# A graph layer that finds each node's first 25 neighbours: an earlier index search, and one mask of left-over nodes in place of two

## The chip, the cores and the metric

The kernel runs on one core of a Trainium2 chip. The metric is the device time of one execution in microseconds. TensorE (PE in the profile) multiplies matrices into PSUM, VectorE (DVE) and ScalarE (ACT) work on elements, GpSimd (POOL) issues the indirect DMAs, SyncE (SP) the direct ones.

## The reference

Eight graphs of 2048 nodes with 256 features. Each node takes the 25 of its neighbours with the lowest numbers, the largest value of each feature over them, a product with a weight, and a normalised residual. Cut to what matters:

```python
mask = A != 0
scores = jnp.where(mask, -jnp.arange(N), -inf)
vals, idx = jax.lax.top_k(scores, 25)
feats = jnp.where(valid[..., None], x[idx], -inf)
agg = feats.max(axis=2)
agg = jnp.where((degree <= 25)[..., None], jnp.maximum(agg, 0.0), agg)
h = jnp.concatenate([x, agg], axis=-1)
out = layernorm(x + relu(h @ W + b))
```

## The kernel before

A tile is 128 nodes; there are 128 tiles, 16 to a graph. A tile's 2048 possible neighbours are 16 blocks of 128. The work of a tile is spread over a pipeline of steps: in one step an engine works on tiles of several ages, named by their lag (now, one, two, three, up to eleven). There is no scheduler; each engine runs its own list of instructions in the written order, and semaphores order the engines against each other.

Tile "one": TensorE turns the sign of the adjacency (flip, two halves), ScalarE casts it to `mask` (masks), TensorE ranks the neighbours within pairs of blocks (rank_in_group, four groups of four blocks in two PSUM banks), and ScalarE turns each group's ranks into `code` (codes): 64 for the first neighbour of a pair of blocks, 63 for the second, lower for others, 0 for no neighbour. A group's bank is free for the next group once its code is done.

The first and second neighbour of each pair are picked by matrix product: `pick[0]` (ScalarE, first_picks, tile "two") and `pick[1]` (VectorE, second_picks, L586, tile "three") select rows of x in `picks`, as four chunks of four picks, into two PSUM buffers. Neighbours beyond the second of their pair are left over. To find them, VectorE makes `picked` (L580: -1 where the code is over 62.5), and TensorE sums for each pair of blocks `mask` and `picked` against `value_of` (word_sums, tile "two", 32 products a tile). VectorE takes the largest eight words of each half (top_words), merges them, and writes the ten row numbers `idx` (L824). GpSimd then issues ten gathers, one for each (gather, L389). These rows land in three groups of four, four and two, each with its own semaphore, in a buffer `rows` that has two halves and that ScalarE fills with zeros first (zero_rows, L893).

VectorE takes the maximum of the chunks and of the gathered rows for tile "three" in the same step: chunk 0 with rows 0 to 3 (first_chunk, L610), rows 4 to 7 into chunk 1 (meet, L603) and that into the rest (next_chunk, L616), rows 8 and 9 into chunk 2 (L603 with 512 elements) and that on (L616), then chunk 3 (halve, L629 and L630; finish, up to `agg`, L638). Each such step frees the chunk's PSUM buffer for TensorE, and agg frees `rows` for zero_rows of the tile after next. In VectorE's list the search for tile "two" and the chunks of tile "three" are interleaved.

Nodes whose first 25 these ten rows and the picks don't cover are put on a list, up to 128 for each graph, and handled again: their rows are fetched by 25 list gathers (L496), two in each of 13 of 16 steps, which stand ahead of the tile's own gathers on GpSimd. The list's maxima, products and normalisation are spread over the steps too. At the end stand the product with W, the statistics and the store, for tiles "eight" to "eleven".

On TensorE a step runs: picks chunk 0, word_sums, flip half 0, chunk 1, flip half 1, output, ranks 0 and 1, chunk 2, ranks 2 and 3, turn_h (the columns of tile "eight", which waits for the third code), the list's output where it is due, chunk 3. On ScalarE: zero_rows, masks, first_picks, codes, hT, the next sign, normalisation.

## Time and profile before

| | us |
|---|---|
| median of 3 runs | 2306.28 |
| lowest and highest | 2303.82, 2307.12 |
| the profiled execution | 2302.64 |
| its span, first to last instruction | 2301.0 |
| busy: TensorE, VectorE | 1926.5, 1928.8 |
| busy: GpSimd, ScalarE | 1647.6, 1519.4 |

The span is some 2 us shorter than the execution. Busy time leaves out waiting, register and semaphore instructions; a gather is busy on GpSimd while it is issued, and lands later. "Idle before" is the time that an engine stood still ahead of an instruction, with what ended it; "issue" is idle time for which the trace shows no releaser. A line is that of the program before; 128 tiles make the counts.

### The profile page before, as it was taken

What the parts mean: (1) busy time and instruction counts of PE and PEld (TensorE: products, weight loads), DVE (VectorE), ACT (ScalarE), POOL (GpSimd) and SP (SyncE); (2) the same over time, 40 slices, a digit from 0 to 9 for tenths busy, and PEclk for the clock granted to TensorE, in tenths of its full rate; (3) what the DMA queues carried; (4) which work ended last, traced back from release to release, by engine and by line L of the source; (5) the groups of instructions that cost most, each with busy time, mean ns of one, the idle gap of its engine ahead of it and who ended that gap; (6) DMA issues with size and microseconds to landing.
All of it is one profiled execution on the core that took longest, in us unless ns stands there. A gap on an engine that the chain in (4) does not pass through costs nothing.

```text
span 2301.0 us, 49407 instructions
## 1 busy us (share of the span) xinstructions
PE 1926.5 (84%) x17928; PEld 1743.3 (76%) x17928; DVE 1928.8 (84%) x4402; ACT 1519.4 (66%) x1810; POOL 1647.6 (72%) x1538
## 2 busy tenths in 40 slices
PE   5788988888888888888888898888888888888861
PEld 4687877787787877787878787778778777788851
DVE  5777878997889888997889988899889998898865
ACT  5666766767676776675766676677676776767620
POOL 5666666777767777777777777677776777777744
PEclk8999999999999999999999999999999999999985
DMA  5343343444434444434444444334444444443322
GB/s 169 100 135 115 121 133 126 131 150 132 159 123 135 154 127 145 145 128 133 152 129 138 148 131 154 125 128 153 134 141 141 132 139 141 131 142 121 116 69 69
DMA packets 146541, 304.56 MB, mean 132 GB/s; under 512 B 41519, under 2 KB 99684, under 8 KB 129015
## 3 DMA queue, kind: packets, MB, share of 16 engines
q1 hardware_dynamic: 73264, 185.23, 23.5%
q0 software_dynamic: 72960, 115.52, 17.3%
q8 instruction: 148, 2.42, 0.4%
q14 instruction: 169, 1.38, 0.2%
HBM read 371.85 MB, written 17.83 MB: 169 GB/s over the span
## 4 chain that ended last, share of the span: by engine, by line
POOL 54%; issue 26%; DVE 9%; DMA 7%; POOLq 2%; PE 1%; DVEq 0%; ACT 0%; SPq 0%
POOL rows L389 47%; DMA rows<-in_x_dram,idx 6%; POOL list_rows L496 6%; DVE ps_pick L603 3%; DVE rows L616 3%; PE ps_y L1105 1%; POOLq L400 1%; POOLq L408 1%; POOLq L409 1%; PE ps_pick L1059 0%; DMA list_rows<-in_x_dram 0%; DVE idx L824 0%; DVE most_in L822 0%; DVE absent L820 0%; POOL out_dram L507 0%
## 5 line engine op out<-in xcount | busy, mean ns | idle before, releaser
L389 POOL DMA_INDIRECT rows<-in_x_dram,idx x1280 | 1406.6, 1099 | 534.4 <-issue 387.3
L1059 PE MATMUL ps_pick<-xp,pick 128*128 128x256 f32 x8192 | 1091.6, 287 | 96.6 <-DVE rows L616 93.8
L1059 PEld LDWEIGHTS ps_pick<-xp,pick 128*128 128x128 f32 x8192 | 1007.7, 191 | 114.4 <-issue 95.3
L893 ACT ACTIVATE rows<-zeros 128x2560 f32<-128x2560 f32 x128 | 299.9, 2343 | 300.4 <-DVE agg L638 300.2
L603 DVE TENSOR_TENSOR ps_pick<-ps_pick,rows 128x1024 f32<-128x1024 f32 (+1 forms) x256 | 246.3, 962 | 180.1 <-DMA rows<-in_x_dram,idx 164.9
L871 ACT CAST mask<-ps_work 128x1024 f16<-128x1024 bf16 x256 | 256.4, 1002 | 151.6 <-PE ps_work L1005 151.3
L881 ACT ACTIVATE code<-ps_work 128x512 bf16<-128x512 f32 x512 | 277.5, 595 | 118.4 <-PE ps_work L1019 118.0
L616 DVE TENSOR_TENSOR rows<-ps_pick,rows 128x1024 f32<-128x1024 f32 x256 | 309.9, 1211 | 1.2 <-issue 0.5
L1005 PE MATMUL ps_work<-ident_h,sign_sb 128*128 128x128 bf16 x2048 | 158.1, 221 | 130.8 <-DVEq L799 122.5
L496 POOL DMA_INDIRECT list_rows<-in_x_dram,list_idx x200 | 201.2, 1006 | 89.7 <-issue 89.7
L1087 PE MATMUL ps_y<-w_sb,hT 128*128 128x256 f32 x1024 | 258.0, 397 | 0.0
L886 ACT ACTIVATE pick<-code,first_bias 128x2048 fp32r<-128x2048 bf16 x128 | 256.7, 2006 | 0.2 <-PE ps_pick L1059 0.2
L863 ACT ACTIVATE sign_sb<-adj_sb 128x2048 bf16<-128x2048 uint32 x128 | 245.1, 1914 | 5.9 <-DMA adj_sb<-in_adj_dram 5.9
L1005 PEld LDWEIGHTS ps_work<-ident_h,sign_sb 128*128 128x128 bf16 x2048 | 123.0, 98 | 149.8 <-issue 148.7
L610 DVE TENSOR_TENSOR rows<-ps_pick,rows 128x1024 f32<-128x1024 f32 x128 | 155.5, 1215 | 80.3 <-DMA rows<-in_x_dram,idx 80.0
L1087 PEld LDWEIGHTS ps_y<-w_sb,hT 128*128 128x128 f32 x1024 | 194.5, 200 | 24.3
L1017 PE MATMUL ps_work<-mask,rank_in 128*128 128x512 f16 x512 | 185.5, 386 | 8.6 <-ACT mask L871 6.2
L586 DVE TENSOR_SCALAR pick<-code 128x2048 fp32r<-128x2048 bf16 x128 | 164.4, 1284 | 8.1 <-issue 5.9
L1019 PEld LDWEIGHTS ps_work<-mask,less_h 128*128 128x128 f16 x1024 | 101.2, 99 | 77.0 <-issue 4.4
L1019 PE MATMUL ps_work<-mask,less_h 128*128 128x128 f16 x1024 | 142.0, 221 | 0.0
L1036 PE MATMUL ps_found<-value_of,mask 128*128 128x125 f16 x1024 | 132.8, 223 | 10.8 <-DVE picked L580 10.8
L1038 PE MATMUL ps_found<-value_of,picked 128*128 128x125 f16 x1024 | 131.4, 220 | 0.0
(132 smaller groups left out, 2631.9 us busy)
## 6 DMA issues: line engine op xcount, KB each, us to landing
adj_sb<-in_adj_dram SPq DMA_DIRECT2D x128, 1024.0 KB
rows<-in_x_dram,idx POOLq DMA_INDIRECT x1280, 2.4
x_sb<-in_x_dram SPq DMA_DIRECT2D x128, 128.0 KB
out_dram<-res SPq DMA_DIRECT2D x128, 128.0 KB
x_piece<-in_x_dram SPq DMA_DIRECT2D x56, 256.0 KB
list_rows<-in_x_dram,list_idx POOLq DMA_INDIRECT x200, 2.8
list_rows<-in_x_dram SPq DMA_DIRECT2D x1, 2048.0 KB, 10.5
w_sb<-in_L_gnn_W_dram SPq DMA_DIRECT2D x1, 512.0 KB, 11.2
```

The lines of the kernel that those rows point to most:

```text
L389: pool.indirect_dma_start(out=rows[:, b, k, :], out_offset=None, in_=x_rows, in_offset=bass.IndirectOffsetOnAxis(ap=idx[:, b, k:k + 1], ax ...
L496: pool.indirect_dma_start(out=list_rows[:, k, :], out_offset=None, in_=x_rows, in_offset=bass.IndirectOffsetOnAxis(ap=list_idx[:, k:k + 1] ...
L603: return free(dve.tensor_tensor(chunks[c][:, 0:k, :], chunks[c][:, 0:k, :], rows[:, three.p % 2, ROWS_OF[c].start:ROWS_OF[c].stop, :], ALU ...
L616: dve.tensor_tensor(far, chunks[c][:], far, ALU.max).then_inc(chunk_free[c], 1)
L863: act.activation(sign_sb[:], adj_sb[:].bitcast(U32), ACT.Sign, accum_out=degree[:, r:r + 1]).then_inc(sign_done, 1)
L871: act.copy(mask[:, 8 * h:8 * h + 8, :], ps_mask[h]).then_inc(mask_done[h], 1)
L881: act.activation(code[:, b, 4 * q:4 * q + 4, :], ps_group[q][:], ACT.Relu).then_inc(code_done[q], 1)
L886: act.activation(pick[0][:], code[:, two.p % 2, :, :], ACT.Relu, bias=first_bias[:, 0:1]).then_inc(pick_done[0], 1)
L893: act.activation(rows[:, two.p % 2, :, :].rearrange("p k c -> p (k c)"), zeros[:].broadcast_to((P, G * C)), ACT.Copy).then_inc(zeroed, 1)
L1005: last = pe.transpose(ps_mask[h][:, k, :], sign_sb[:, c * P:(c + 1) * P], ident_h[:])
L1059: last = pe.matmul(ps_pick[c % 2][:, o, :], pick[q][:, k, :], xp[:, three.half, k, part, :], start=(k == blocks[0] and part == 0), stop=(k ...
L1087: last = pe.matmul(ps_y[:], hT[:, c, :], w_sb[:, c, :], start=False, stop=(c == 2 * KC - 1))
```

## The change

The search for tile "two" runs to its end ahead of chunk 1 of tile "three" (chunk 0 stands inside it, behind the first merge), and `words_read` is signalled ahead of chunk 0. ScalarE writes, ahead of each code group, the square of the rank less 31.5 into `left`. VectorE replaces that in place by 1 where the square is under 31.5 x 31.5 - 31.5 = 960.75, that is for codes 1 to 62, else 0: the left-over nodes alone. TensorE multiplies `left` by `value_of`: 16 products a tile in place of 32. `left` has one buffer, so the first square waits for the word products of the tile before. `picked` is gone.

```diff
-MADE_FIRST = 11
-MADE = 30
+MADE_FIRST = 12
+MADE = 31
+MIDDLE = 31.5
-        picked = sb("picked", [P, KB, P], F16)
+        left = sb("left", [P, KB, P], BF16)
-            def picked_already(one):
+            def left_over(one):
                 done(dve, code_done[NQ - 1], one.t)
-                dve.tensor_scalar(picked[:], code[:, one.p % 2, :, :], CODE - L + 0.5, -1.0, ALU.is_gt,
-                                  ALU.mult).then_inc(picked_done, 1)
+                dve.tensor_scalar(left[:], left[:], MIDDLE * MIDDLE - MIDDLE, None, ALU.is_lt).then_inc(left_done, 1)
...
                     both = top_words(two, 1)
-                if three:
-                    first_chunk(three)
                 if two:
                     after(both)
                     dve.sem_inc(words_read, 1)
                     first = free(dve.max(out=most_in[:, 0:8], in_=most[:]))
                 if three:
-                    met = meet(three, 1)
+                    first_chunk(three)
...
-                if three:
-                    next_chunk(three, 1, met)
...
+                if three:
+                    next_chunk(three, 1, meet(three, 1))
                 list_work(g, p, half)
...
                 if one:
-                    picked_already(one)
+                    left_over(one)
...
                     done(act, pick_done[1], one.t, 2)
+                    done(act, words_sum, one.t, 1)
+                act.activation(left[:, 4 * q:4 * q + 4, :], ps_group[q][:], ACT.Square, bias=middle[:, 0:1])
                 act.activation(code[:, b, 4 * q:4 * q + 4, :], ps_group[q][:], ACT.Relu).then_inc(code_done[q], 1)
...
-                done(pe, picked_done, two.t)
+                done(pe, left_done, two.t)
...
-                    pe.matmul(ps_words[c // 8][:, c % 8 // 2, :], mask[:, c, :], value_of[:, c, :],
-                              start=(c % 2 == 0), stop=False)
-                    last = pe.matmul(ps_words[c // 8][:, c % 8 // 2, :], picked[:, c, :], value_of[:, c, :],
-                                     start=False, stop=(c % 2 == 1))
+                    last = pe.matmul(ps_words[c // 8][:, c % 8 // 2, :], left[:, c, :], value_of[:, c, :],
+                                     start=(c % 2 == 0), stop=(c % 2 == 1))
```

On VectorE in a step of the early stretch, from the second words to idx and the chunks behind it, before (the rows_in semaphores are the landings of the gathered rows, chunk_done those of TensorE's chunks):

```order
L592 MAX most<-ps_work 128x8
L610 TENSOR_TENSOR rows<-ps_pick,rows 128x1024 [waits rows_in0_0,chunk_done0]
L800 MAX most_in<-most 128x8 [waits dve_step]
L603 TENSOR_TENSOR ps_pick<-ps_pick,rows 128x1024 [waits rows_in0_1,chunk_done1]
L805 MATCH_REPLACE most_left<-most_in,most 128x16 [waits dve_step]
L616 TENSOR_TENSOR rows<-ps_pick,rows 128x1024 [waits dve_step,chunk_free0]
L813 MAX most_in<-most_left 128x8 [waits dve_step]
L820 TENSOR_SCALAR absent,n_absent<-most_in 128x10 [waits dve_step]
L822 TENSOR_SCALAR most_in<-most_in,node_end 128x10
L824 SCALAR_TENSOR_TENSOR idx<-absent,most_in 128x10 [waits dve_step]
L603 TENSOR_TENSOR ps_pick<-ps_pick,rows 128x512 [waits rows_in0_2,chunk_done2]
```

The same place in the changed program, whose lines differ by one to five:

```order
L593 MAX most<-ps_work 128x8
L799 MAX most_in<-most 128x8 [waits dve_step]
L611 TENSOR_TENSOR rows<-ps_pick,rows 128x1024 [waits rows_in0_0,chunk_done0]
L804 MATCH_REPLACE most_left<-most_in,most 128x16 [waits dve_step]
L810 MAX most_in<-most_left 128x8 [waits dve_step]
L817 TENSOR_SCALAR absent,n_absent<-most_in 128x10 [waits dve_step]
L819 TENSOR_SCALAR most_in<-most_in,node_end 128x10
L821 SCALAR_TENSOR_TENSOR idx<-absent,most_in 128x10 [waits dve_step]
L604 TENSOR_TENSOR ps_pick<-ps_pick,rows 128x1024 [waits rows_in0_1,chunk_done1]
L617 TENSOR_TENSOR rows<-ps_pick,rows 128x1024 [waits dve_step,chunk_free0]
L604 TENSOR_TENSOR ps_pick<-ps_pick,rows 128x512 [waits rows_in0_2,chunk_done2]
```

The two operations on chunk 1 moved from inside the search to behind idx, and the first merge moved ahead of chunk 0.

On ScalarE, from the first picks to the next sign, before:

```order
L886 ACTIVATE pick<-code,first_bias 128x2048 [waits code_done3,chunk_done1]
L881 ACTIVATE code<-ps_work 128x512 [waits pick_done1,code_sum0]
L881 ACTIVATE code<-ps_work 128x512 [waits code_sum1]
L881 ACTIVATE code<-ps_work 128x512 [waits code_sum2]
L881 ACTIVATE code<-ps_work 128x512 [waits code_sum3]
L863 ACTIVATE sign_sb,degree<-adj_sb 128x2048 [waits mask_t1,adj_in]
```

and in the changed program:

```order
L887 ACTIVATE pick<-code,first_bias 128x2048 [waits code_done3,chunk_done1]
L881 ACTIVATE left<-ps_work,middle 128x512 [waits words_sum,pick_done1,code_sum0]
L882 ACTIVATE code<-ps_work 128x512
L881 ACTIVATE left<-ps_work,middle 128x512 [waits code_sum1]
L882 ACTIVATE code<-ps_work 128x512
L881 ACTIVATE left<-ps_work,middle 128x512 [waits code_sum2]
L882 ACTIVATE code<-ps_work 128x512
L881 ACTIVATE left<-ps_work,middle 128x512 [waits code_sum3]
L882 ACTIVATE code<-ps_work 128x512
L862 ACTIVATE sign_sb,degree<-adj_sb 128x2048 [waits mask_t1,adj_in]
```

A square stands ahead of each code and takes over its waits; the first also waits for the word products.

## Rows read from the trace of the kernel before

**Rows 1.** The page, chain of work that ended last: shares of the span by engine.

```profile
POOL 54%; issue 26%; DVE 9%; DMA 7%; POOLq 2%; PE 1%; DVEq 0%; ACT 0%; SPq 0%
```

**Rows 2.** L586, 46 to 349 us and 349 to 2211: count, ns min/median/max, first and last start.

```profile
L586 DVE TENSOR_SCALAR pick<-code x18: 1208/1247/1466, 52.9 to 338.6; 128x2048 fp32r<-128x2048 bf16 x18
...
L586 DVE TENSOR_SCALAR pick<-code x109: 1206/1228/1467, 357.7 to 2199.7; 128x2048 fp32r<-128x2048 bf16 x109
```

**Rows 3.** L389: what ended GpSimd's idle time, then who waited for its rows (us, times).

```profile
  DVE idx L824: 146.2, 50
...
  DVE ps_pick L603: 164.9, 112
```

**Rows 4.** Timeline, GpSimd, 79 to 97 us: start, us, line (the eighth gather).

```profile
91.32 1.00 POOL L389 DMA_INDIRECT rows<-in_x_dram,idx  x1 [0.30 <-issue]
```

**Rows 5.** Timeline, VectorE, 79 to 97 us.

```profile
83.17 0.69 DVE L629 TENSOR_TENSOR rows<-ps_pick,rows 128x512 f32<-128x512 f32 x1
...
85.29 0.42 DVE L638 TENSOR_TENSOR agg<-ps_pick,rows 128x256 f32<-128x256 f32 x1
...
86.30 1.23 DVE L586 TENSOR_SCALAR pick<-code 128x2048 fp32r<-128x2048 bf16 x1
...
88.76 1.21 DVE L610 TENSOR_TENSOR rows<-ps_pick,rows 128x1024 f32<-128x1024 f32 x1
...
93.74 1.23 DVE L603 TENSOR_TENSOR ps_pick<-ps_pick,rows 128x1024 f32<-128x1024 f32 x1 [3.70 <-DMA rows<-in_x_dram,idx]
...
96.78 0.17 DVE L824 SCALAR_TENSOR_TENSOR idx<-absent,most_in 128x10 int32<-128x10 f32 x1
```

**Rows 6.** Groups by line, GpSimd, 46 to 349 us, then 349 to 2210.

```profile
L389 POOL DMA_INDIRECT rows<-in_x_dram,idx x180 | 193.8, 1077 | 108.2 <-DVE idx L824 58.8 <-issue 49.1 <-DVE list_row L697 0.3
...
L389 POOL DMA_INDIRECT rows<-in_x_dram,idx x1090 | 1201.9, 1103 | 410.4 <-issue 335.5 <-DVE idx L824 74.3 <-DVE again L684 0.6
L496 POOL DMA_INDIRECT list_rows<-in_x_dram,list_idx x172 | 173.0, 1006 | 54.5 <-issue 54.5
```

**Rows 7.** The page, busy us of engines, with share of the span and instructions.

```profile
PE 1926.5 (84%) x17928; PEld 1743.3 (76%) x17928; DVE 1928.8 (84%) x4402; ACT 1519.4 (66%) x1810; POOL 1647.6 (72%) x1538
```

**Rows 8.** Timeline, ScalarE, 79 to 97 us.

```profile
85.75 2.35 ACT L893 ACTIVATE rows<-zeros 128x2560 f32<-128x2560 f32 x1 [5.54 <-DVE agg L638]
...
92.65 1.08 ACT L881 ACTIVATE code<-ps_work 128x512 bf16<-128x512 f32 x2
93.91 1.08 ACT L881 ACTIVATE code<-ps_work 128x512 bf16<-128x512 f32 x2 [0.18 <-PE ps_work L1019]
```

**Rows 9.** Groups by line and shape, whole span: busy us, mean ns, idle before.

```profile
L881 ACT ACTIVATE code<-ps_work 128x512 bf16<-128x512 f32 x512 | 277.5, 595 | 118.4 <-PE ps_work L1019 118.0
...
L886 ACT ACTIVATE pick<-code,first_bias 128x2048 fp32r<-128x2048 bf16 x128 | 256.7, 2006 | 0.2 <-PE ps_pick L1059 0.2
L871 ACT CAST mask<-ps_work 128x1024 f16<-128x1024 bf16 x256 | 256.4, 1002 | 151.6 <-PE ps_work L1005 151.3 <-issue 0.2
L863 ACT ACTIVATE sign_sb<-adj_sb 128x2048 bf16<-128x2048 uint32 x128 | 245.1, 1914 | 5.9 <-DMA adj_sb<-in_adj_dram 5.9
...
L580 DVE TENSOR_SCALAR picked<-code 128x2048 f16<-128x2048 bf16 x128 | 87.1, 681 | 5.1 <-ACT code L881 4.9 <-DVE bias_parts L572 0.2
...
L1038 PE MATMUL ps_found<-value_of,picked 128*128 128x125 f16 x1024 | 131.4, 220 | 0.0
...
L905 ACT ACT_TABLE_LOAD x1 | 1.3, 1283 | 0.0
```

**Rows 10.** Timeline around 1310 us: ScalarE's codes, then TensorE's chunk 3.

```profile
1309.30 1.08 ACT L881 ACTIVATE code<-ps_work 128x512 bf16<-128x512 f32 x2 [0.88 <-PE ps_work L1019]
...
1310.38 2.12 PE L1059 MATMUL ps_pick<-xp,pick 128*128 128x256 f32 x16
```

**Rows 11.** Core: span and mean granted TensorE clock.

```profile
core 0: 2301.0 us, clock 0.964
```

More of the change, by code:

```diff
@@ L85, in build @@
         first_bias = sb("first_bias", [P, 1])
+        middle = sb("middle", [P, 1])
         zeros = sb("zeros", [P, 1])
@@ L192, in build @@
         code_done = sems("code_done", NQ)
-        picked_done = sem("picked_done")
+        left_done = sem("left_done")
         pick_done = sems("pick_done", L)
@@ L353, in _ @@
             select(rank_in[:], [[-1, P]], ALU.not_equal, CODE, cm=1)
-            for ap, value in ((ones_h[:], 1.0), (less_h[:], -1.0), (first_bias[:], 1.0 - CODE),
+            for ap, value in ((ones_h[:], 1.0), (less_h[:], -1.0), (first_bias[:], 1.0 - CODE), (middle[:], -MIDDLE),
                               (zeros[:], 0.0), (ones[:], 1.0), (eps_sb[:], EPS)):
```

## The prediction, made before the changed kernel ran

> **What bounds the kernel now.** I read the chain of work that ended last first. It runs mostly through GpSimd, 54%, with 26% "issue" and only 9% VectorE [rows 1]. So the spine is the queue of indirect DMAs that fetch ten rows a tile. Two views then say why that queue takes 17 us a tile. VectorE's mask for the second pick starts once a tile: 18 starts lie between 52.9 and 338.6 us, a period of 285.7/17 = 16.81 us, before any list work; 109 starts lie between 357.7 and 2199.7, a period of 1842.0/108 = 17.06 us [rows 2]. By the view of the gathers' line, GpSimd sat 146.2 us until VectorE had written idx, 50 times, and VectorE sat 164.9 us until rows had landed, 112 times [rows 3]. Each waits for the other: a ring.
>
> The timelines show the ring link by link. The eighth gather of a tile begins at 91.32 and lasts 1.00 [rows 4]; at 93.74, that is 1.42 us after its end, VectorE begins the maximum for chunk 1 (L603), having idled 3.70 us [rows 5]. Only behind it and the second maximum of that chunk come the last steps of the search for the next tile, and idx (L824) is written at 96.78 + 0.17 = 96.95, 3.21 us after L603 began [rows 5]. Until idx is there no gather of the next tile can start. Before the change the search for tile t+1 hangs on rows of tile t that are fetched late in the queue.
>
> How much is GpSimd's own work? In the early stretch its 180 gathers are busy 193.8 us and idle 108.2, of which 58.8 is the wait for idx. Every gather has some 0.30 us of issue ahead of it in any case (49.1 us of issue over 162 gathers), so 18 waits hide 18 x 0.30 = 5.4 and 53.4 can go: (193.8 + 108.2 - 53.4)/18 = 13.8 us a tile is the floor there. In the late stretch 1090 gathers take 1201.9 + 410.4 and 172 list gathers 173.0 + 54.5 us; 74.3 is wait for idx, some 65 of it above the usual gap, and over 109 tiles the floor is 17.06 - 65/109 = 16.46 us [rows 6]. GpSimd is nearly full there already. All waits for idx together are worth 146.2 - 50 x 0.30 = 131.2 us [rows 3], the most this change can bring along that way.
>
> **The change, part by part.** *Search ahead of chunk 1.* VectorE's instructions are the same in number; L603 for chunk 1 and its L616 move behind idx. The first maximum of chunk 0 (L610, 1.21 us, begun at 88.76 [rows 5]) stays ahead. Of the 3.21 us from L603 to idx two maxima of 1.2 us go, and 0.8 stay; with the small maximum ahead of them it is 1.0. So idx would be there near 88.76 + 1.21 + 1.0 = 91.0 instead of 96.95. GpSimd's eighth gather is then still to end, at 92.32 [rows 4], with two more behind it. The wait for idx goes in this tile, and L603 no longer stands in it. VectorE pays nothing: its work is the same, and L603 waits for its rows with the search already done. What is late next is not VectorE, which is busy 1928.8/128 = 15.07 us a tile [rows 7], but the ring through ScalarE below.
>
> *Eight activations for four.* A code group of 512 takes 595 ns, and two back to back take 1.08 us, 0.54 apart [rows 8, 9]. No row shows the square. From below it is the same instruction without a bias column, 0.595. A bias column costs 2006 - 1914 = 92 ns at 2048 elements (the pick against the sign [rows 9]), which makes 0.69; from above stands the mask cast, 1.00 us for twice the elements out of the same banks [rows 9]. I take 0.69: it is nearest to the code's row, from which the square differs in the bias and the function alone. A pair is then 1.08 + 0.09 = 1.17 us. ScalarE's load rises from 1519.4/128 = 11.87 us [rows 7] by 4 x 0.63 to 14.4 a tile, less than either period.
>
> But it sits in a ring of its own: the last maximum of a tile (agg, L638) frees the rows for zero_rows, then masks, pick, codes; the third code lets TensorE turn the columns and start chunk 3, which VectorE's last maxima need. From zero_rows at 85.75 to the first code at 92.65: 6.90 us [rows 8]. Three pairs to the third code: 3 x 1.17 = 3.51. From the end of a third code (1309.30 + 0.54) to chunk 3 at 1310.38: 0.54; chunk 3: 2.12 [rows 10]. From the halving at 83.17 to the end of agg, 85.29 + 0.42: 2.54, and 0.04 to the next zero_rows [rows 5, 8]. The sum is 15.65 us. With single codes it was (93.91 + 0.54) - 85.75 = 8.70 in place of 10.41 [rows 8], 13.94, covered by the 16.8 of the gather ring. So the squares cost nothing while a tile takes over 15.65 us, and set the end below that. The new mask waits for the fourth code, 6.90 + 4.68 = 11.58 after zero_rows; with its 0.68 and what follows it is ready ahead of chunk 3's end at 6.90 + 3.51 + 0.54 + 2.12 = 13.07.
>
> *The added wait.* The first square waits for the previous tile's word products. Eight activations, the turned columns and the next sign stand behind it. On TensorE those products stand ahead of the turn whose result ScalarE has already cast to the masks by then, so the wait has always been met.
>
> *One mask, one product.* The mask is again 2048 elements of 16 bits on VectorE, at 681 ns [rows 9]; its far bound is the 1.23 us of L586 [rows 5], 0.55 us more, off the ring by 0.8 us. Of 32 word products a tile 16 go. The 1024 of one such group are busy 131.4 us [rows 9], overlapped; at most 2 x 131.4/128 = 2.1 us a tile leave TensorE, which is waited for in no step of the ring there. I count nothing.
>
> Two rules of the Trainium skill speak against this. At the line of the square root the whole trace holds one table load of 1283 ns, none per tile [rows 9]. The Trainium skill ("ScalarE: Activation LUTs", section "What ACT_TABLE_LOAD costs") says that each switch to a set without the needed function costs a load and a drain; by that, a square outside the square root's set would pay in every tile. By the changed program's order L906, the same line, has one load again.
> ScalarE is busy 66% of the span and VectorE 84% [rows 7]. The same page of the Trainium skill (section "Rules for kernel authors") would have cheap elementwise work on VectorE. By the trace it would cost four reads of 512 from PSUM, 0.69 us each like the halving [rows 5], and 15.07 + 2.76 = 17.8 us a tile on VectorE, more than now; I follow the rows.
>
> **The sum.** Early stretch: from 16.81 to the larger of 13.8 and 15.65, 18 x 1.16 = 21 us. Late stretch: 65 us of waits, less 8 that I keep back, since in three of sixteen tiles GpSimd has no list gathers and VectorE's and TensorE's list work holds the tile longer than GpSimd (about 1 us in each of the seven rounds of sixteen tiles): 57. Together 78. The profiled execution took 2302.64 us, 2301.0 of it span: 2224.6. The median of the runs stands 3.64 above it, so I predict 2228 us.
>
> **Rivals.** *All waits go* (0.09): the ring through ScalarE is shorter than summed, and GpSimd alone sets the pace: 2306.3 - 131.2 = 2175. For it: the 6.90 us hold a wait for the second mask's turn, which follows what VectorE has read. Against: 15.65 against 13.8 is wide.
> *The ScalarE ring binds everywhere* (0.16): a square at its upper bound, 1.00, makes a pair 1.48 and the ring 16.6, above the late floor of 16.46, with list tiles over it: (16.81 - 16.6) x 18 + (17.06 - 16.7) x 109 = 43 saved, 2263; with further list work 2285.
> *No gain* (0.08): idx comes early, but the search now stands behind L610 and that waits for its own rows, so the gather queue keeps its pace: 2306. Against: L610 waits for the fourth gather, L603 for the eighth. A table load of 1.28 in the ring, 15.65 + 1.28 = 16.9, would end here too; 0.01 of this chance is for it.
> *Slower* (0.10): TensorE, with half of its word products gone, pauses more and its granted clock, 0.964 of full in the mean [rows 11], lies at 1.2 instead of 2.4 GHz in more of the tiles. Chunk 3 then takes 4.24 and the ring 15.65 + 2.12 + 0.3 = 18.1. At 0.964 some 7% of the time is at the lower level. The kernel before takes (285.7 + 1842.0)/125 = 17.02 a tile in the mean, my forecast 17.02 - 78/127 = 16.4, so it decides from (17.02 - 16.4)/(18.1 - 16.4) = 36% of the tiles on; in 70% it gives 2306 + (0.70 - 0.36) x 1.7 x 127 = 2379. Against: 93% of the span is at the upper level, and a shorter tile takes idle time from TensorE too.
>
> **How the numbers follow.** My forecast has 0.57; with the first two rivals the faster side has 0.82. Within 0.2%, about what a measurement of this kernel can tell from no change, 0.08; slower 0.10. The range reaches from all waits gone, 2175, to the ScalarE ring with its list work, 2290, and leaves 0.18 out.
>
> **What would show it.** GpSimd's wait for idx falls from 146.2 us to under 40; VectorE still waits for rows in the late stretch, about 1 us a tile, but behind idx. The period of L587 is 15.5 to 16 early and near 16.5 late. Two activations take near 1.17 us where two took 1.08. In early tiles L630, the halving, waits for chunk 3. If the period early stays at 16.8, the ring through ScalarE or the clock is mis-sized; if the wait for idx stays, the first step of the argument is wrong.

## The result, and the profile after

The changed kernel takes 2247.31 us in the median (2245.56 to 2249.13), the kernel before in the same runs 2305.05: a ratio of 0.975, with a 95% interval of 0.9733 to 0.9766. That is 58 us saved; the forecast was 78, 2228 us in a range of 2175 to 2290. The sign and the place were right, the size a third too large. The profiled execution took 2249.13 us with a span of 2247.5, 53.5 under the span of before.

The page of the changed kernel, busy us by engine and then the chain that ended last:

```profile
PE 1826.6 (81%) x15880; PEld 1612.8 (72%) x15880; DVE 1957.7 (87%) x4402; ACT 1781.4 (79%) x2322; POOL 1671.0 (74%) x1539
...
POOL 34%; DVE 26%; issue 21%; DMA 6%; ACT 6%; PE 5%; POOLq 2%; DVEq 0%; ACTq 0%; SPq 0%
```

Against [rows 1] GpSimd's share of the chain fell from 54% to 34% and VectorE's rose from 9% to 26%: the two engines now share the chain. ScalarE, at no share before, has 6%. Against [rows 7] TensorE lost 99.9 us of work and ScalarE gained 262.

The second mask's line in the early stretch, 46 to 349.5 us, and in the late one, 335 to 2160: count, duration in ns, first and last start:

```profile
L587 DVE TENSOR_SCALAR pick<-code x20: 1208/1226/1237, 53.5 to 341.7; 128x2048 fp32r<-128x2048 bf16 x20
...
L587 DVE TENSOR_SCALAR pick<-code x108: 1207/1227/1465, 341.7 to 2145.4; 128x2048 fp32r<-128x2048 bf16 x108
```

The early period is 288.2/19 = 15.17 us, against 16.81 in [rows 2]; the late one is 1803.7/107 = 16.86 against 17.06. So an early tile gained 1.64 us where 1.16 was forecast, and a late tile 0.20 where 0.52 was.

The waits of the changed kernel: engine and line, what it waited for, us in all, times, longest:

```profile
DVE ps_pick L604 <- DMA rows<-in_x_dram,idx: 71.1, 56, 3.6
...
PE ps_work L1018 <- ACT code L882: 65.2, 128, 2.2
...
DVE rows L611 <- DMA rows<-in_x_dram,idx: 54.5, 48, 2.3
...
POOL rows L391 <- DVE idx L821: 40.7, 40, 11.6
```

GpSimd's wait for idx fell from 146.2 us to 40.7, and VectorE's at chunk 1 from 164.9 to 71.1 [rows 3]. The ring of the gather queue is open. TensorE's rank products now wait for ScalarE's codes 128 times, once a tile: the mark of the squares.

For the experiments I take the two periods over the same tiles in every kernel, which shifts them a little against the windows above: the mean distance between starts of VectorE's second mask, from tile 2 to 17 (early) and from 18 to 126 (late). "Delay" is the mean time, over tiles 20 to 125, from the end of the eighth gather's issue to VectorE's chunk 1. These means are worked out from the starts and ends in the traces.

| kernel | median us | early period | late period | delay |
|---|---|---|---|---|
| before | 2305 to 2309 | 16.92 | 17.09 | 1.77 |
| changed | 2247.31 | 15.17 | 16.84 | 2.45 |
| order alone | 2229.74 | 14.62 | 16.79 | |
| mask alone | 2331.36 | 16.84 | 17.33 | 1.98 |
| before, sign later | 2338.80 | 16.92 | 17.33 | 1.98 |
| changed, list first | 2230.33 | 15.17 | 16.64 | |
| changed, no list maxima | 2224.19 | 15.17 | 16.64 | |
| order alone, list first | 2213.92 | 14.54 | 16.60 | 3.79 |
| the same, sign ahead of hT | 2211.53 | 14.59 | 16.58 | 3.50 |
| changed, half a square more | 2333.36 | 16.79 | 17.34 | |
| changed, one square later | 2272.01 | 15.04 | 17.12 | |

An early period counts some 17 times and a late one 109 times: from before to changed, 1.75 x 17 + 0.25 x 109 = 30 + 27 = 57 us.

### The profile page after: what moved, and what is told of

Same layout as the page of the kernel before. It is cut to its first block, busy times and chain, and to the rows that moved or that the text cites. A ratio compares the mean times of both kernels' runs of the same rounds, so it can differ in the third digit from the quotient of the medians.

```text
span 2247.5 us, 45825 instructions
## 1 busy us (share of the span) xinstructions
PE 1826.6 (81%) x15880; PEld 1612.8 (72%) x15880; DVE 1957.7 (87%) x4402; ACT 1781.4 (79%) x2322; POOL 1671.0 (74%) x1539
## 4 chain that ended last, share of the span: by engine, by line
POOL 34%; DVE 26%; issue 21%; DMA 6%; ACT 6%; PE 5%; POOLq 2%; DVEq 0%; ACTq 0%; SPq 0%
POOL rows L391 27%; POOL list_rows L498 6%; DMA rows<-in_x_dram,idx 5%; DVE pick L587 3%; DVE most L593 3%; DVE ps_pick L604 2%; DVE rows L611 2%; PE ps_pick L1058 2%; DVE rows L617 2%; ACT pick L887 2%; ACT left L881 2%; DVE list_top L719 2%; DVE rows L630 2%; DVE ps_pick L631 2%; ACT code L882 1%
## 5 line engine op out<-in xcount | busy, mean ns | idle before, releaser
L1058 PE MATMUL ps_pick<-xp,pick 128*128 128x256 f32 x8192 | 1078.7, 285 | 84.7 <-DVE rows L617 57.6
L1058 PEld LDWEIGHTS ps_pick<-xp,pick 128*128 128x128 f32 x8192 | 995.4, 189 | 114.4 <-issue 66.7
L881 ACT ACTIVATE left<-ps_work,middle 128x512 bf16<-128x512 f32 x512 | 362.7, 708 | 3.7 <-PE ps_work L1020 3.4
L882 ACT ACTIVATE code<-ps_work 128x512 bf16<-128x512 f32 x512 | 320.0, 625 | 0.0
L604 DVE TENSOR_TENSOR ps_pick<-ps_pick,rows 128x1024 f32<-128x1024 f32 (+1 forms) x256 | 246.1, 961 | 79.2 <-DMA rows<-in_x_dram,idx 71.1
L870 ACT CAST mask<-ps_work 128x1024 f16<-128x1024 bf16 x256 | 256.3, 1002 | 63.5 <-PE ps_work L1006 61.7
L498 POOL DMA_INDIRECT list_rows<-in_x_dram,list_idx x200 | 213.1, 1065 | 102.3 <-issue 97.7
L862 ACT ACTIVATE sign_sb<-adj_sb 128x2048 bf16<-128x2048 uint32 x128 | 253.8, 1983 | 4.5 <-DMA adj_sb<-in_adj_dram 4.5
L1086 PE MATMUL ps_y<-w_sb,hT 128*128 128x256 f32 x1024 | 249.4, 387 | 0.0
L1018 PE MATMUL ps_work<-mask,rank_in 128*128 128x512 f16 x512 | 190.6, 384 | 71.4 <-ACT code L882 65.2
L1086 PEld LDWEIGHTS ps_y<-w_sb,hT 128*128 128x128 f32 x1024 | 189.0, 195 | 22.2
L611 DVE TENSOR_TENSOR rows<-ps_pick,rows 128x1024 f32<-128x1024 f32 x128 | 156.8, 1225 | 55.2 <-DMA rows<-in_x_dram,idx 54.5
L1018 PEld LDWEIGHTS ps_work<-mask,rank_in 128*128 128x128 f16 x512 | 49.7, 97 | 103.6 <-issue 94.8
```

The costliest lines, as they stand in the source:

```text
L498: pool.indirect_dma_start(out=list_rows[:, k, :], out_offset=None, in_=x_rows, in_offset=bass.IndirectOffsetOnAxis(ap=list_idx[:, k:k + 1] ...
L604: return free(dve.tensor_tensor(chunks[c][:, 0:k, :], chunks[c][:, 0:k, :], rows[:, three.p % 2, ROWS_OF[c].start:ROWS_OF[c].stop, :], ALU ...
L870: act.copy(mask[:, 8 * h:8 * h + 8, :], ps_mask[h]).then_inc(mask_done[h], 1)
L881: act.activation(left[:, 4 * q:4 * q + 4, :], ps_group[q][:], ACT.Square, bias=middle[:, 0:1])
L882: act.activation(code[:, b, 4 * q:4 * q + 4, :], ps_group[q][:], ACT.Relu).then_inc(code_done[q], 1)
L1058: last = pe.matmul(ps_pick[c % 2][:, o, :], pick[q][:, k, :], xp[:, three.half, k, part, :], start=(k == blocks[0] and part == 0), stop=(k ...
```

## The experiments

**The order alone.** The kernel before with VectorE's new order, without squares: `picked` and 32 word products stay.

```diff
-                if three:
-                    first_chunk(three)
...
-                    met = meet(three, 1)
+                    first_chunk(three)
...
-                if three:
-                    next_chunk(three, 1, met)
...
+                if three:
+                    next_chunk(three, 1, meet(three, 1))
```

> The kernel before with VectorE's new order alone: no squares, two masks, 32 word products a tile. If the gather ring was what bound the kernel (my theory), the whole gain of 58 us stays, and the stretch ahead of the list work, freed of the ring through ScalarE, drops from 15.2 us a tile towards GpSimd's 13.9 to 14.5: 2230 to 2247 us. If the gain came from the single word product and mask (rival), this stays near 2305, at least above 2285.

Measured: 2229.74 us (2226.01 to 2234.04), 0.9658 of before, interval 0.9635 to 0.9681. The order alone brings 79 us, as much as I had forecast for the whole change. The other half of the change, the squares and the one mask, costs 17.6 on top (21 by the two ratios to the kernel before in the same runs). The early period is 14.62 here and 15.17 with the squares, the late one 16.79 and 16.84: 0.55 x 17 + 0.05 x 109 = 15 us. What stops the early tiles at 14.62, above the 13.8 and 13.94 of the forecast's two rings without squares, was not tested. The trace shows that the way from zero_rows to the end of the third code takes 9.20 us in the mean early tile, where the forecast had 8.70, so the ring through ScalarE may be what holds them.

**The mask alone.** The changed kernel with VectorE's old order: the squares, the one mask and 16 word products. Against the kernel before, cut to ScalarE's part of the edit:

```diff
...
+                    done(act, words_sum, one.t, 1)
+                act.activation(left[:, 4 * q:4 * q + 4, :], ps_group[q][:], ACT.Square, bias=middle[:, 0:1])
                 act.activation(code[:, b, 4 * q:4 * q + 4, :], ps_group[q][:], ACT.Relu).then_inc(code_done[q], 1)
```

> The changed kernel with VectorE's old order: squares, one mask, 16 word products, chunk 1 inside the search. My theory: nothing is gained, 2300 to 2310 us, since the squares lie beside the gather ring and TensorE is not waited for. Rival (fewer products pay): 2260 to 2290. Second rival (squares cost): 2315 or more.

Measured: 2331.36 us (2328.52 to 2335.96), 1.0111 of before, interval 1.0086 to 1.0135: 1% slower, which is small but clear of the noise. Its waits:

```profile
POOL rows L391 <- DVE idx L825: 165.3, 62, 11.6
...
PE ps_work L1020 <- ACT code L884: 58.2, 115, 2.2
```

Early tiles lost nothing (16.84 against 16.92): there the squares hide behind the gather ring, as forecast. Late tiles lost 0.24 us each, 26 us in all. ScalarE's ring is hardly it: the early tiles of the changed kernel run in 15.17 us with the same squares. The gathers' own times did not change (1102 ns in the mean before, 1105 here, late), but chunk 1 began 1.98 us after the eighth gather where it had begun 1.77 after it. Its rows landed later, and in the old order idx stands behind them. Chunk 3 was late too, by some 0.65 us counted from zero_rows, so two causes were open.

**The sign later.** The kernel before, with 1.27 us of ScalarE work ahead of the next tile's sign. Codes and chunk 3 are not touched.

```diff
+        spare = sb("spare", [P, 10, P], mybir.dt.uint8)
...
+                if one:
+                    act.activation(spare[:], mask[:, 0:10, :], ACT.Relu)
                 if now:
                     signs(now)
```

> The kernel before, with one more ScalarE activation (1280 elements of the mask, into a tile that nobody reads, some 1.3 us) between hT and the next tile's sign. It asks why the mask alone, with the old order, cost 22 us. Its chunk 3 and its codes are not touched. Theory A: the sign frees the adjacency buffer, a later sign issues the 1 MB adjacency load later, and that load then runs beside the gathers of chunk 1, whose rows land 0.2 us later in each tile (VectorE's chunk 1 began 1.77 us after the end of the eighth gather's issue in the kernel before, 1.98 with the mask alone). By A this kernel takes 2320 to 2335, and VectorE's wait for rows at L604 rises above 180 us in all (164.9 before). Theory B: with the mask alone the loss came by chunk 3, for which the halving waited 21.4 us where it had waited 9.7, and the adjacency load is not in it. By B this kernel takes 2303 to 2312 and the wait for rows stays within 160 to 170.

Measured: 2338.80 us (2334.76 to 2353.99), 1.015 of before, interval 1.0095 to 1.0205. The waits of VectorE for rows of chunk 1, and of GpSimd for idx:

```profile
DVE ps_pick L604 <- DMA rows<-in_x_dram,idx: 180.9, 117, 4.8
POOL rows L390 <- DVE idx L825: 170.3, 64, 13.3
```

The time lies 4 us above what theory A gave, the rest is as it said: the wait for rows passes 180 us, and the late period and the delay are those of the mask alone, 17.33 and 1.98. So work ahead of the sign is enough for the loss: the sign comes later, and with it the next adjacency load of 1 MB. The traces show this load at the place. Its packets of 8192 bytes were still in flight at the end of the eighth gather's issue in 16 of the 106 tiles 20 to 125; there the gathered rows landed 2.89 us after that end in the mean, and 1.66 after it in the other 90. In the kernel before it was 3 of 106 tiles, with the mask alone 10. By these counts the load makes some 13 x 1.23/106 = 0.15 of the 0.25 us by which the rows land later here, and by the same sum some 0.08 of 0.27 with the mask alone (an estimate). What makes the rest is open: the turn of the signs on TensorE is later too, and for the mask alone chunk 3 is not ruled out as a part.

**Chunk 0 where it was.** The changed kernel, with chunk 0 ahead of the first merge and so `words_read` behind it.

```diff
+                if three:
+                    first_chunk(three)
                 if two:
                     after(both)
                     dve.sem_inc(words_read, 1)
...
-                if three:
-                    first_chunk(three)
```

> The changed kernel, but chunk 0 stands again ahead of the first merge and of the signal that the words are read. If leaving chunk 1 out of the search is what pays, this stays within 6 us of the changed kernel's 2247. If the earlier signal (TensorE's second turn, ScalarE's second mask) carries part of the gain, it is 2255 to 2275.

Measured: 2249.18 us (2246.48 to 2255.37), 0.9757, interval 0.9731 to 0.9782. The same as the changed kernel: the place of chunk 0 and the early signal carry nothing that can be seen. Of VectorE's order the move behind idx is what counts.

**The list ahead of chunk 1.** The late period stood 0.4 us above the forecast floor of 16.46. GpSimd's list gathers had grown. One of them in the changed kernel, start and duration, with VectorE beside it:

```profile
549.42 1.00 POOL L391 DMA_INDIRECT rows<-in_x_dram,idx  x1 [0.30 <-issue]
...
549.42 1.23 DVE L604 TENSOR_TENSOR ps_pick<-ps_pick,rows 128x1024 f32<-128x1024 f32 x1 [1.34 <-DMA rows<-in_x_dram,idx]
...
550.72 1.00 POOL L498 DMA_INDIRECT list_rows<-in_x_dram,list_idx  x1 [0.30 <-issue]
...
551.90 1.21 DVE L739 TENSOR_TENSOR list_rows<-list_rows 128x1024 f32<-128x1024 f32 x1
...
552.03 1.96 POOL L498 DMA_INDIRECT list_rows<-in_x_dram,list_idx  x1 [0.30 <-issue]
```

A gather beside L604, which reads one operand from PSUM and one from SBUF, takes 1.00 us; the one beside L739, which reads both from SBUF, takes 1.96. Of 200 list gathers 15 take over 1.5 us here, all 15 beside an L739; in the kernel before it was one. The Trainium skill ("GPSIMD Engine Reference", section "1. Specifications") says that GpSimd shares its SBUF interfaces with VectorE and that VectorE instructions with two SBUF inputs contend for them; the trace agrees, 1.96 against 1.00.

What decides is which of the two began first. In the changed kernel 31 gathers of either kind began while a list maximum had more than 0.13 us to run, and all 31 ended 0.87 us after it. The 15 that began ahead of one took 0.99 to 1.09. So a gather is not slowed in proportion, it waits for the maximum's end. To test it, the list's maxima go ahead of chunk 1, where they meet few of the list gathers (2 of 200 still take over 1.5 us there):

```diff
+                list_work(g, p, half)
                 if three:
                     next_chunk(three, 1, meet(three, 1))
-                list_work(g, p, half)
```

> The changed kernel with the list's VectorE work again straight behind idx, ahead of chunk 1. In the changed kernel list gathers are held more (mean 1065 ns against 1006), by my reading because the list's maxima over two SBUF operands now run while GpSimd issues list gathers. If so, their mean falls back to 1000 to 1020 ns and the time falls by 8 to 17 us, to 2230 to 2240. Rival: GpSimd is held by whichever work meets it, the loss moves to other gathers, and the time stays within 5 us of 2247.

Measured: 2230.33 us (2225.76 to 2234.00), 0.9671, interval 0.9647 to 0.9696, 17 less than the changed kernel. GpSimd's groups, in the changed kernel and then here:

```profile
L391 POOL DMA_INDIRECT rows<-in_x_dram,idx x1280 | 1413.1, 1104 | 444.2 <-issue 401.0 <-DVE idx L821 40.7 <-DVE list_idx L708 1.2
...
L488 POOL DMA_INDIRECT list_x<-in_x_dram,list_row x8 | 13.1, 1632 | 2.4 <-issue 2.4
```

```profile
L391 POOL DMA_INDIRECT rows<-in_x_dram,idx x1280 | 1408.6, 1100 | 446.3 <-issue 396.5 <-DVE idx L821 48.3 <-DVE again L685 1.2
...
L488 POOL DMA_INDIRECT list_x<-in_x_dram,list_row x8 | 8.0, 998 | 2.4 <-issue 2.4
```

GpSimd's busy time falls by 213.1 - 201.4 = 11.7 us at the list gathers (their lines stand with the next run), 4.5 at the tiles' own and 5.1 at list_x, 21.3 together. So the loss did not move to other gathers, and what GpSimd gains covers the 17.

**No list maxima.** The same from the other side: the five large maxima of the list (L739) are replaced by maxima of one column, so that the listed nodes' result is left out, and nothing is moved.

```diff
-                free(dve.tensor_tensor(list_rows[:, 0:4, :], list_rows[:, 0:4, :], list_rows[:, k:k + 4, :], ALU.max))
+                free(dve.tensor_tensor(list_edge[:, 0:1], list_rows[:, 0, 0:1], list_rows[:, k, 0:1], ALU.max))
```

> The changed kernel without the five large maxima over the list's rows (a one-column maximum stands in their place, so the listed nodes' result is left out). If those maxima, with both operands in SBUF, are what holds the list gathers, the mean of a list gather falls from 1065 to below 1015 ns and the time by 15 to 28 us (17 us of holding and some of the 6.1 us a graph of VectorE's own work), to 2219 to 2232. Rival: the list gathers are long because the queue is denser; then their mean stays above 1045 and the time within 8 us of 2247.

Measured: 2224.19 us in the median of three executions (2222.38 to 2227.72), 0.964, interval 0.9617 to 0.9664. A fourth took 6127.69 us, for which I have no cause; it is left out. The list gathers' group in three kernels (count, busy us, mean ns, idle before): changed, list first, no list maxima:

```profile
L498 POOL DMA_INDIRECT list_rows<-in_x_dram,list_idx x200 | 213.1, 1065 | 102.3 <-issue 97.7
```

```profile
L498 POOL DMA_INDIRECT list_rows<-in_x_dram,list_idx x200 | 201.4, 1007 | 98.6 <-issue 93.0 <-DVE list_idx L708 2.8 <-DVE idx L821 2.7
```

```profile
L498 POOL DMA_INDIRECT list_rows<-in_x_dram,list_idx x200 | 199.5, 998 | 104.3 <-issue 99.4 <-DVE idx L821 4.9
```

Both take the mean back to what [rows 6] have, 1006, and both have a late period of 16.64 and an early one of 15.17, unchanged. Moving the maxima is worth 17 us, removing them 23.

**The order with the list first, no squares.** Both findings together: the kernel before, new order, list ahead of chunk 1.

> The kernel before with the new order alone, and the list's work ahead of chunk 1: both effects together, no squares. If they are independent, 2230 less the 17 us of the second: 2208 to 2218, below both kernels. If they are two names of one effect, 2225 to 2232.

Measured: 2213.92 us (2210.15 to 2214.56), 0.9588, interval 0.957 to 0.9606. It beats both kernels: 33 us under the changed one, 16 of it from the list (2229.74 - 2213.92) and 17.6 from the squares (2247.31 - 2229.74). The two effects add up. GpSimd's gathers and list gathers in this kernel:

```profile
L389 POOL DMA_INDIRECT rows<-in_x_dram,idx x1280 | 1413.2, 1104 | 434.0 <-issue 386.7 <-DVE idx L820 44.5 <-ACT list_z L947 1.8
...
L496 POOL DMA_INDIRECT list_rows<-in_x_dram,list_idx x200 | 201.4, 1007 | 94.3 <-issue 91.8 <-DVE idx L820 2.4
```

**Half a square more.** To see the squares' price per tile, the changed kernel with a further square of 256 elements ahead of each code, into a tile that nobody reads.

```diff
+        spare = sb("spare", [P, 2, 2, P], mybir.dt.uint8)
...
+                act.activation(spare[:, q % 2, :, :], ps_group[q][:, 0:2, :], ACT.Square, bias=middle[:, 0:1])
                 act.activation(code[:, b, 4 * q:4 * q + 4, :], ps_group[q][:], ACT.Relu).then_inc(code_done[q], 1)
```

> The changed kernel with one more square of half a group ahead of each code, written to a place that nobody reads. If the ring through ScalarE sets the early stretch, three of them ahead of the third code lengthen it by about 1.2 us: from 15.2 to near 16.4 us a tile there, and the whole to 2270 to 2295. If ScalarE only has load, not a ring (79% busy), the time stays within 6 us of 2247.

Measured: 2333.36 us (2329.69 to 2336.22), 1.0112, interval 1.0091 to 1.0133. That is 86 above the changed kernel, and no theory expected over 2295. ScalarE's timeline has the extra square at a pitch of 0.36 us, so three ahead of the third code are 1.08. The early period rose by 1.62 and the late one by 0.50: early some 0.5 more than that, and late, where the ring should have stayed under the period, all of it. Three stretches of one tile (the codes, chunk 3, the next chunk 0), for the instructions on the chunks' buffers: from and to, length, busy us and count of PE, PEld and DVE, then the granted clock, the DMA share and GB/s.

```profile
208.40:213.40 5.00, 1.36 (x12) 1.23 (x11) 2.90 (x3) 0.98 0.25 72
213.40:216.20 2.80, 2.80 (x13) 2.80 (x14) 0.00 (x0) 0.50 0.24 68
216.20:218.90 2.70, 2.66 (x21) 2.45 (x20) 1.85 (x4) 0.92 0.50 126
```

Chunk 3 stands at 0.50 of the full clock, 1.2 GHz: its first 13 of 16 products fill 2.80 us, where a whole chunk takes 2.12 in [rows 10]. In the trace as a whole chunk 3 takes over 2.5 us in 36% of the late tiles and in 44% of the early ones, and 2.65 us in the mean early, against 2.13 in the changed kernel, where 1% of the late ones do. What TensorE did ahead of it is in the waits:

```profile
PE ps_work L1020 <- ACT code L884: 135.2, 180, 2.5
...
DVE left L583 <- ACT code L884: 83.8, 57, 8.6
...
DVE rows L631 <- PE ps_pick L1060: 62.5, 73, 2.1
```

TensorE paused between the rank products, 135.2 us where the changed kernel has 65.2, and VectorE's halving (L631) then waited for chunk 3 73 times where it was 28. So early 1.08 + (2.65 - 2.13) = 1.60 of the measured 1.62. Late, the ring of nearly 17 us now sets most tiles: the halving starts within 0.2 us of chunk 3's end in 73% of them, against 19% in the changed kernel. There 45% of the late tiles had taken under 16.5 us, here 20%: a ring is to be set against each tile, not against the mean. The longer late tiles grew as well, by 0.6 us at the three-quarter point (17.38 to 17.97), and why was not tested.

**One square, later.** The changed kernel with one square of all 2048 codes in place of four, behind the columns hT, and VectorE's mask at the end of its step.

```diff
...
+            def squares(one):
+                done(act, words_sum, one.t, 1)
+                done(act, code_done[NQ - 1], one.t)
+                act.activation(left[:], code[:, one.p % 2, :, :], ACT.Square, bias=middle[:, 0:1]).then_inc(squared, 1)
...
+                if one:
+                    squares(one)
...
```

> The changed kernel, but the square is taken once of the finished codes (2048 elements) behind the columns, and the mask of left-over nodes is made at the end of VectorE's step: ScalarE's load stays, its place in the ring goes. By the ring theory the early stretch falls from 15.2 to about 14.7 us a tile and the time to that of the order alone, 2226 to 2240. If the load of the squares or VectorE's mask is what costs, it stays at 2243 to 2255.

Measured: 2272.01 us (2269.39 to 2276.73), 0.984, interval 0.9823 to 0.9857: 25 slower than the changed kernel. The ring got only 0.13 us shorter in early tiles, and late tiles lost 0.28. TensorE's word products and ScalarE's masks, with what ended the idle time before them:

```profile
L1043 PE MATMUL ps_found<-value_of,left 128*128 128x125 f16 x1024 | 82.4, 223 | 212.1 <-DVE left L583 212.1
...
L871 ACT CAST mask<-ps_work 128x1024 f16<-128x1024 bf16 x256 | 256.8, 1004 | 161.6 <-PE ps_work L1012 161.1
```

The mask now comes too late for the word products, and TensorE runs its list in order: the turns of the signs stand behind them, and ScalarE's masks behind those, 161.1 us of wait where the changed kernel has 61.7. I had looked at the ring that became shorter and not at who reads `left`.

**The sign ahead of hT.** The fastest kernel, with the sign some 0.5 us earlier, to see whether the load's place costs there too.

```diff
+                if now:
+                    signs(now)
                 if eight:
                     columns(eight)
-                if now:
-                    signs(now)
```

> The fastest kernel so far (the new order with the list's maxima ahead of chunk 1, no squares; 2213.92) with ScalarE's sign for the next tile ahead of the copy hT, so that the adjacency load is issued some 0.5 to 0.6 us earlier. By theory A (the load's place against the gathers costs time) it takes 2195 to 2211; by theory B 2212 to 2218. A third way, against both: hT is now 2 us later, TensorE's output product and the next turn stand behind it, and the time rises to 2220 or more.

Measured: 2211.53 us (2208.51 to 2213.73), 0.9579, interval 0.9539 to 0.962: not to be told from 2213.92, and between the ranges of the two theories. The load did move: it was in flight at the end of the eighth gather's issue in 1 of 106 tiles, against 14 with the sign behind hT, and the rows landed 1.63 us after that end in place of 1.81. In these two kernels VectorE comes to chunk 1 3.5 to 3.8 us after the eighth gather, where the mask alone had it there after 1.98, so landing 0.2 us sooner or later matters little. That this is also why the squares cost late tiles 0.24 us in the old order and 0.05 in the new one is argued, not shown: in the changed kernel VectorE comes after 2.45.

## Why the prediction was right, and where its sizes were off

**The gather ring and its opening: right.** The chain through idx was read link by link, and the experiments bear it out: the order alone brings 79 us. Of the signs named ahead, GpSimd's wait for idx fell from 146.2 us to 40.7 (forecast under 40). VectorE's wait at chunk 1, 71.1 us, now stands behind idx; the one at chunk 0, 54.5 us, still stands ahead of it. The halving L630 waits for chunk 3 in 12 of the first 20 tiles, as said. The sizes were missed: early tiles take 15.17 us where 15.5 to 16 was said, late ones 16.84 where near 16.5 was, and two activations 1.05 where 1.17 was.

**Early tiles, 21 forecast, 30 measured.** The ring through ScalarE does bind there (the halving starts within 0.2 us of chunk 3's end in 81% of these tiles), but it is 15.17 us long and not 15.65. ScalarE's timeline of one early tile of the changed kernel:

```profile
202.69 2.35 ACT L894 ACTIVATE rows<-zeros 128x2560 f32<-128x2560 f32 x1 [1.13 <-DVE agg L639]
...
209.59 0.69 ACT L881 ACTIVATE left<-ps_work,middle 128x512 bf16<-128x512 f32 x1
210.16 0.60 ACT L882 ACTIVATE code<-ps_work 128x512 bf16<-128x512 f32 x1
210.64 0.70 ACT L881 ACTIVATE left<-ps_work,middle 128x512 bf16<-128x512 f32 x1
211.21 0.62 ACT L882 ACTIVATE code<-ps_work 128x512 bf16<-128x512 f32 x1
211.69 0.72 ACT L881 ACTIVATE left<-ps_work,middle 128x512 bf16<-128x512 f32 x1
212.25 0.64 ACT L882 ACTIVATE code<-ps_work 128x512 bf16<-128x512 f32 x1
```

The square takes 0.69 to 0.72 us, as bounded. The pair is mis-sized: its pitch is 210.64 - 209.59 = 1.05 us, not 1.17. A code starts 0.57 us after its square and the next square 0.48 after the code, each before the one ahead has ended. The prediction had two codes "0.54 apart" from their 1.08 us together; but each lasts 0.595, so the second starts 1.08 - 0.595 = 0.49 after the first, and 2 x 0.49 with the bias column's 0.09 would have given 1.07. From the first square to the end of the third code are 212.25 + 0.64 - 209.59 = 3.30 us in place of 3.51.

The mean of the early tiles gives every link (forecast in brackets): zero_rows to the first square 6.69 (6.90), to the end of the third code 3.30 (3.51), to chunk 3 0.31 (0.54), chunk 3 2.13 (2.12), to the end of agg 2.70 (2.54), to the next zero_rows 0.03 (0.04). So three terms were each some 0.2 us too long and one 0.16 too short. The 6.90 matches this tile, but it came from one tile, and holds waits.

**Late tiles, 57 forecast, 27 measured.** The floor of 16.46 took GpSimd's own work as fixed. It isn't: the new order puts the list's maxima beside the list gathers, whose mean rose from 1006 to 1065 ns. That costs 17 us by the kernel with the list first, 23 by the one without the maxima. Late tiles lose some 5 us more to the squares. Without both the late period is 16.60, 0.49 under before, 53 us in place of 57: 12 us of the 65 would have had to be kept back, not 8.

**"The squares cost nothing while a tile takes over 15.65 us, and set the end below that": wrong as a rule.** It holds early in the old order, but not late: there tiles of 17 us grew by 0.24 and the kernel by 22 us, by a path that the prediction did not have, the later sign among others. And the forecast itself had early tiles at the squares' ring, so by its own terms the order alone could only be better. I never summed that kernel. In the new order the squares cost 17.6 us from 2229.74 to 2247.31 and 16.4 from 2213.92 to 2230.33. The 16 word products saved bought nothing that could be seen; TensorE gave up 99.9 us of work and no kernel with the squares was faster than the same without them.

**The added wait: right.** In the waits of the changed kernel no activation waits for the word products.

**Table loads: as the rows said.** L906 has one load of 1283 ns in the changed kernel too, so the square needs none of its own. Squares on VectorE instead were not tried.

**The rivals.** *All waits go*: no, 40.7 us stay and the early ring binds. *The ScalarE ring binds everywhere*: its condition, a square of 1.00 us, was not met, and its time, 2263 to 2285, was too high; but the ring does bind in the early tiles, at 15.17. *No gain* is out by the time. *Slower by the clock* is out for this kernel. The granted clock in three stretches of it is the number behind the busy times of PE, PEld, DVE, ACT and POOL:

```profile
60.00:320.00 260.00, 225.66 (x2054) 202.21 (x2054) 228.32 (x523) 233.17 (x299) 189.78 (x174) 1.00 0.42 137
320.00:1000.00 680.00, 570.20 (x5016) 504.23 (x5014) 616.20 (x1387) 559.71 (x734) 519.71 (x471) 1.00 0.44 140
1000.00:2100.00 1100.00, 922.41 (x8082) 816.77 (x8082) 986.23 (x2238) 904.53 (x1178) 845.34 (x766) 1.00 0.43 139
```

It is at 1.00 where the kernel before had 0.96, 0.98 and 0.98 in the same stretches. TensorE's longest pause in a tile fell from 1.61 to 0.83 us in the mean early and from 1.42 to 1.08 late; that this is the reason is not shown, since the kernel with half a square more has 1.00 and 1.05, at a clock of 0.96. But the rival's mechanism is real and near: 0.36 us more for each code on ScalarE brought it about, and with the longer ring it cost 86 us.

## What to carry to other kernels

When a search and a reduction are interleaved on one engine and the search feeds a DMA queue, put the whole search first: here this reordering alone was worth 79 us. An edit that is put at nothing "because it hides" has to be summed against the kernel as the other edits leave it, tile by tile, and not against the mean period of before; here the hidden half cost a fifth of the gain. When instructions move on VectorE, look at what then runs beside the queue on GpSimd, and at every reader that stands in order behind them. One price of this kind is still in all these kernels: the second mask, which the next section has.

## What the runs showed of the hardware

A gather's issue on GpSimd took 1.00 us alone, beside a VectorE maximum with one operand in PSUM, or when it began ahead of a maximum with both operands in SBUF. When such a maximum was already running, the issue ended 0.87 us after the maximum did, up to 1.98 us long (31 gathers of the changed kernel, 0.866 to 0.875).

The second mask on VectorE (one operand, SBUF to SBUF) holds gathers too, and in both orders of starting. In the changed kernel 64 of the 65 that began while it ran ended 0.86 to 0.87 us after it, and the 57 that began up to 0.45 us ahead of it ended 0.12 us after it. That is some 85 us of issue time over the span, four times what the list's maxima cost there (20 us). One case from the kernel before:

```profile
1199.87 1.71 POOL L389 DMA_INDIRECT rows<-in_x_dram,idx  x1 [0.30 <-issue]
...
1200.24 1.21 DVE L586 TENSOR_SCALAR pick<-code 128x2048 fp32r<-128x2048 bf16 x1
```

The mask ends at 1201.45 and the gather at 1201.58. No run here moved the mask.

Two ScalarE activations of 128x512 from PSUM, 0.69 and 0.60 us long, follow each other at a pitch of 1.05 us; a third of 128x256, 0.47 to 0.55 long, adds 0.36.

TensorE's granted clock fell to 0.50 for chunk 3 when the pauses ahead of it, waits for ScalarE's codes, doubled (65.2 to 135.2 us over the trace): 0.36 us more of ScalarE work for each code became a chunk 0.5 us longer in the mean of the early tiles.

With 1.27 us of ScalarE work ahead of the sign, whose end releases a 1 MB load, the rows of the eighth gather landed 0.25 us later in the mean (1.85 us after its issue in place of 1.60), and the kernel took 30 us more. In the tiles where that load's packets were still in flight they landed 2.89 us after it, in the others 1.66.
